# Output projection and shared down projection of an attention + mixture-of-experts layer: plain 4-byte products in place of products of rounded high and low parts

**Profiler page.** One profiled execution on the slowest core, in us unless ns is written; L12 is line 12 of the kernel. 1 busy time (PEld: TensorE's weight loads), 2 busy tenths in 40 slices (PEclk: granted clock), 3 DMA queues, 4 the chain that ended last, 5 costly groups with the idle time before them and its releaser, 6 DMA issues.

```text
span 525.6 us, 9844 instructions
## 1 busy us (share of the span) xinstructions
PE 461.9 (88%) x3202; PEld 261.0 (50%) x3202; DVE 312.2 (59%) x859; ACT 352.7 (67%) x548; POOL 185.6 (35%) x243
## 2 busy tenths in 40 slices
PE   1496999999999999999999997997797899999981
PEld 1484333233323333333334442466685799998871
DVE  6977336733395313743157676587976466666646
ACT  3246889998998989989987775754151355555520
POOL 3632012016678033671212034017065044444410
PEclk9969799999999999999999998999798799999996
DMA  7131105443892539623359703056125333444268
GB/s 205 32 80 46 27 19 162 119 98 102 198 341 65 116 93 304 199 78 82 100 152 360 297 22 101 2 125 178 39 82 161 82 111 113 124 128 124 82 217 293
DMA packets 61243, 69.09 MB, mean 131 GB/s; under 512 B 12259, under 2 KB 53443, under 8 KB 60579
## 3 DMA queue, kind: packets, MB, share of 16 engines
q1 hardware_dynamic: 57371, 58.21, 39.0%
q0 software_dynamic: 3408, 9.34, 5.0%
q10 hardware_dynamic: 416, 0.92, 0.7%
HBM read 32.68 MB, written 26.22 MB: 112 GB/s over the span
## 4 chain that ended last, share of the span: by engine, by line
PE 57%; DVE 15%; ACT 10%; issue 7%; DMA 3%; POOL 2%; SPq 2%; another core or an unknown queue 1%; ACTq 0%; DVEq 0%; POOLq 0%
PE ps L1640 17%; PE ps L1620 11%; ACT prob L823 10%; PE ps L1824 8%; PE ps L1843 4%; PE ps L1766 3%; PE ps L1676 2%; PE ps L1560 2%; PE ps L1847 2%; PE ps L1815 2%; PE ps L1833 2%; PE ps L1581 2%; DVE y_sb L1503 1%; DVE stats L1222 1%; PE ps L1649 1%
## 5 line engine op out<-in xcount | busy, mean ns | idle before, releaser
L823 ACT ACTIVATE prob<-ps 128x1024 f32<-128x1024 f32 (+3 forms) x320 | 259.2, 921 | 37.5 <-PE ps L1620 31.5
L1640 PE MATMUL ps<-prob,v_sb 128*32 128x512 f32 (+3 forms) x1280 | 151.7, 547 | 2.0 <-POOL prob L664 2.0
L1620 PE MATMUL ps<-qk 64*128 64x512 f32 (+3 forms) x640 | 118.8, 433 | 15.0 <-ACT prob L823 11.1
L664 POOL TENSOR_SCALAR_AFFINE_SELECT prob<-prob 128x512 f32<-128x512 f32 x64 | 46.5, 731 | 182.1 <-ACT prob L823 182.0
L1620 PEld LDWEIGHTS ps<-qk 64*128 64x128 f32 x640 | 52.7, 186 | 110.0 <-ACT prob L823 92.6
L759 POOL DMA_INDIRECT pair_out<-yo,xg x39 | 37.4, 959 | 59.0 <-DVE yo L1483 58.7
L1640 PEld LDWEIGHTS ps<-prob,v_sb 128*32 128x32 f32 x1280 | 25.3, 108 | 46.1 <-issue 32.1
L717 POOL DMA_INDIRECT rows_by_expert<-xs,slots x32 | 31.4, 981 | 26.4 <-ACT xs L838 9.2
L1134 DVE COPY o_sb<-ps 128x512 f32<-128x512 f32 x16 | 11.1, 691 | 47.7 <-PE ps L1640 47.7
L1766 PE MATMUL ps<-x2T,ws 128*128 128x512 f32 (+1 forms) x144 | 36.4, 402 | 0.0
L1824 PE MATMUL ps<-w,xt_hi 128*128 x156 | 33.0, 334 | 0.0
(11 more groups left out here) (199 smaller groups left out, 695.5 us busy)
## 6 DMA issues: line engine op xcount, KB each, us to landing
qk<-qT SPq DMA_DIRECT2D x138, 64.0 KB, 2.1
w_parts<-parts SPq DMA_DIRECT2D x16, 352.0 KB
w<-w_parts SPq DMA_DIRECT2D x2, 2816.0 KB, 14.4
xg<-rows_by_expert SPq DMA_DIRECT2D x39, 129.0 KB
yfin<-pair_out SPq DMA_DIRECT2D x8, 512.0 KB, 8.1
raw<-in_w SPq DMA_DIRECT2D x8, 352.0 KB
w_parts_d<-parts SPq DMA_DIRECT2D x16, 176.0 KB
w_parts<-w_parts_d SPq DMA_DIRECT2D x1, 2816.0 KB
```

The source lines that it names most:

```text
L664: nc.gpsimd.affine_select(out=t, in_=t, compare_op=ALU.is_ge, fill=0.0, base=0, pattern=[[0, HPG], [1, P]], channel_multiplier=-1).then_in ...
L823: nc.scalar.activation(prob[:, u % NPB, 2 * hf:2 * hf + 2, c0:CH], ps[:, b:b + 2, c0:CH], ACT.Exp, scale=SCALE).then_inc(exp_done, 1)
L1620: ins = M(ps[:, 2 * (n % NSB) + h, c0:CH], qk[rows, par, PAIRS, kt * P:(kt + 1) * P], qk[rows, par, hf, j * CH + c0:(j + 1) * CH], start=T ...
L1640: ins = M(ps[VW * h:VW * (h + 1), O_BANK, c0:CH], v_sb[:, kt, :], prob[:, u % NPB, h, c0:CH], start=(kt == 0), stop=(u == LAST_OF[j]), ski ...
```

**Old kernel.**

| what | value |
|---|---|
| device time, median of 3 runs (lowest to highest) | 518.02 us (518.02 to 518.49) |
| the profiled execution's own time, first to last instruction (span) | 525.6 us |
| TensorE busy with products (PE) / loading weights (PEld) | 461.9 us (88%) / 261.0 us (50%) |
| scalar engine (ACT) / vector engine (DVE) / GpSimd (POOL) busy | 352.7 (67%) / 312.2 (59%) / 185.6 us (35%) |
| TensorE's clock, mean granted | 0.955 of full speed |
| chain of work that ended last | PE 57%, DVE 15%, ACT 10%, issue 7% |

**Computes.**

```python
    y = jnp.einsum('bhgqk,bkhd->bqhgd', attn, v).reshape(bsz, seqlen, dim)
    return ternary_linear(rms_norm(y), w_proj)            # x @ w_ternary.T
...
    for e in range(n_experts):
        he = jax.nn.silu(xf @ w1[e]) * (xf @ w3[e])
        out = out + combine[:, e:e + 1] * (he @ w2[e])
    shared = jax.nn.silu(xf @ ws1) * (xf @ ws3) @ ws2
    return (out + shared).reshape(b, s, h)
...
x = x + _L0_attn_ref(_layernorm(x, axis=-1), ...)
x = x + _L0_ffn_ref(_layernorm(x, axis=-1), ...)
```

**Change tried.** The output projection and the shared down projection take F32 operands and are one product each instead of two (projection: high and low part of y) or three (down: high by high, high by low, low by high). The high and low copies of `hid` are gone, y is copied once from PSUM instead of split in two, three of these copies being made by the scalar engine (`COPY_ON_ACT`), and `ws2` is loaded as it is, so its piece of splitting, its store and its scratch tensor are gone. The buffer of `hid` is now freed by the down product that reads it (`down_done`).

```diff
-PIECES = [("shared", k) for k in range(KD)] + [("shared down",)]
+PIECES = [("shared", k) for k in range(KD)]
...
-SPLIT_AT = {(1, 3): 3, (1, 11): 4, (1, 23): 3, (2, 11): 5, (2, 23): 4}
+SPLIT_AT = {(1, 3): 2, (1, 11): 4, (1, 23): 3, (2, 11): 5, (2, 23): 4}
...
-LOW_ON_DVE = (0, 4, 5, 6, 7, 8, 9, 10, 11)
-LOW_ON_POOL = (1, 2, 3)
-HIGH_ON_ACT = (("step", 1, 0), ("step", 0, 2), ("step", 4, 2), ("step", 5, 2), ("step", 1, 3), ("step", 4, 3),
-               ("step", 5, 3))
+COPY_ON_ACT = ((1, 0), (0, 2), (1, 3))
+HIGH_ON_ACT = (("step", 4, 2), ("step", 5, 2), ("step", 4, 3), ("step", 5, 3))
...
-        wpT = sb("wpT", [P, KD, D], F32R)
+        wpT = sb("wpT", [P, KD, D], F32)
...
-        hid_hi = sb("hid_hi", [P, 2, CH], F32R)
-        hid_lo = sb("hid_lo", [P, 2, CH], F32R)
+        sb("hold_attention", [P, 4 * CH], F32)
...
-        yT_hi = sb("yT_hi", [P, KD, CH], F32R, last)
-        yT_lo = sb("yT_lo", [P, KD, CH], F32R, last)
+        yT = sb("yT", [P, KD, CH], F32, last)
...
-        ws2 = sb("ws2", [P, 2, SH, D], F32R)
+        ws2 = sb("ws2", [P, SH, D], F32)
...
# GpSimd
-            hidden_low(1)
             send_rows(1, 0)
             send_rows(1, 1)
-            hidden_low(2)
-            hidden_low(3)
             send_rows(2, 0)
...
# scalar engine
+            def copy_y(n, j):
+
+                use = step_use(n, j)
+                act.wait_ge(x_full, use)
+                nc.scalar.copy(yT[:, n, :], ps[:, bank_of(use), :]).then_inc(x_free, 1)
...
             silu(1)
-            hidden_high(0)
-            hidden_high(1)
             silu(2)
...
             silu(3)
-            high_part(1, 3)
-            hidden_high(3)
+            copy_y(1, 3)
             silu(4)
...
# vector engine
+            def copy_y(n, j):
+
+                if (n, j) in COPY_ON_ACT:
+                    xuse["n"] += 1
+                    return
+                bank = next_bank()
+                V.tensor_copy(yT[:, n, :], ps[:, bank, :]).then_inc(x_free, 1)
...
                 if n >= 2:
-                    dve.wait_ge(hid_hi_ready, n - 1)
-                    dve.wait_ge(*hidden_low_done(n - 2))
+                    dve.wait_ge(down_done, n - 1)
                 V.tensor_tensor(hid[0:r, n % 2, :], sil[0:r, n % 2, :], ps[0:r, 2 + n % 2, :], ALU.mult
                                 ).then_inc(hid_ready, 1)
...
             hidden(1)
-            hidden_low(0)
             take_output(g, 3)
...
             hidden(2)
-            both_parts(0, 3)
+            copy_y(0, 3)
             choose(2)
-            both_parts(1, 3)
+            copy_y(1, 3)
             hidden(3)
...
             weigh(3)
-            hidden_low(5)
             place(3)
...
             hidden(FLAT - 1)
-            hidden_low(FLAT - 1)
             finish(1)
...
# TensorE, steps 2 and 3
-                        i = 0
-                        for part in (yT_hi, yT_lo):
-                            for k in range(KD):
-                                o = (t % 2) * D
-                                ins = M(ps[:, bank, o:o + D], part[:, k, t * P:(t + 1) * P], wpT[:, k, :],
-                                        start=(i == 0), stop=(i == 2 * KD - 1))
-                                i += 1
+                        for k in range(KD):
+                            o = (t % 2) * D
+                            ins = M(ps[:, bank, o:o + D], yT[:, k, t * P:(t + 1) * P], wpT[:, k, :],
+                                    start=(k == 0), stop=(k == KD - 1))
...
# TensorE, down
-                pe.wait_ge(hid_hi_ready, n + 1)
-                for t in range(TPC):
-                    for w in (ws2_hi, ws2_lo):
-                        o = (t % 2) * D
-                        M(ps[:, 4 + t // 2, o:o + D], hid_hi[0:r, n % 2, t * P:(t + 1) * P], w[0:r, m, :],
-                          start=(m == 0 and w is ws2_hi and t % 2 == 0), stop=False, skip_group_check=True)
-                pe.wait_ge(*hidden_low_done(n))
+                pe.wait_ge(hid_ready, n + 1)
                 for t in range(TPC):
                     o = (t % 2) * D
-                    ins = M(ps[:, 4 + t // 2, o:o + D], hid_lo[0:r, n % 2, t * P:(t + 1) * P], ws2_hi[0:r, m, :],
-                            start=False, stop=(m == SH - 1), skip_group_check=True)
+                    ins = M(ps[:, 4 + t // 2, o:o + D], hid[0:r, n % 2, t * P:(t + 1) * P], ws2[0:r, m, :],
+                            start=(m == 0 and t % 2 == 0), stop=(m == SH - 1), skip_group_check=True)
                 ins.then_inc(down_done, 1)
```

More of the change, by code:

```diff
@@ L274, in build @@
         ws = sb("ws", [P, 2, KD, 2, FS], F32R)
-        ws2 = sb("ws2", [P, 2, SH, D], F32R)
+        ws2 = sb("ws2", [P, SH, D], F32)
         w13_hi, w13_lo = w13[:, 0], w13[:, 1]
         ws_hi, ws_lo = ws[:, 0], ws[:, 1]
-        ws2_hi, ws2_lo = ws2[:, 0], ws2[:, 1]
         x2T_hi, x2T_lo = ([x2T[:, NC - 1 - j, h] for j in range(NC)] for h in range(2))
@@ L346, in build @@
         hid_ready = sem("hid_ready")
-        hid_hi_ready = sem("hid_hi_ready")
-        hid_lo_pool = sem("hid_lo_pool")
-        hid_lo_dve = sem("hid_lo_dve")
         down_done = sem("down_done")
@@ L375, in build @@
         ws_d = nc.dram_tensor("ws_parts", (P, 2, KD, 2, FS), F32, kind="Internal").ap()
-        ws2_d = nc.dram_tensor("ws2_parts", (P, 2, SH, D), F32, kind="Internal").ap()
         w2_d = nc.dram_tensor("w2_parts_d", (FH, 2, E, 2, D), F32, kind="Internal").ap()
@@ L423, in pieces_of @@
                         for w in range(2)]
-            if kind == "shared down":
-                return [(shared_rows(m), m * D, (D,), ws2_in[m * P:m * P + shared_rows(m), :],
-                         [ws2_d[0:shared_rows(m), part, m, :] for part in range(2)]) for m in range(SH)]
             if kind == "up":
@@ L447, in parts_stored @@
             return 16 * 2 * sum(len(pieces_of(m)) for m in range(n % NSPLIT, n + 1, NSPLIT))
[L449 to L453, removed]
         block = ctx.enter_context(nc.Block())
@@ L528, in _ @@
                          allow_slow_non_contiguous=True).then_inc(padded, 16)
-            next_pieces(0, 7)
+            next_pieces(0, 6)
             for c in range(NC):
                 move(2, c)
-            next_pieces(7, 10)
+            next_pieces(6, 9)
             sp.wait_ge(padded, 16)
             sp.dma_start(rows_d[E * SEG:ROWS, :], pads_d[E * P:PADS * P, :]).then_inc(padded, 16)
-            next_pieces(10, 16)
+            next_pieces(9, 15)
             for c in range(NC):
                 move(3, c)
-            next_pieces(16, len(PIECES))
+            next_pieces(15, len(PIECES))
             for b in range(NSPLIT):
@@ L547, in _ @@
             sp.dma_start(ws[:].bitcast(F32), ws_d).then_inc(ld_ws, 16)
-            sp.dma_start(ws2[:].bitcast(F32)[:, :, 0:SH - 1], ws2_d[:, :, 0:SH - 1]).then_inc(ld_ws, 16)
-            last_rows = shared_rows(SH - 1)
-            sp.dma_start(ws2[0:last_rows].bitcast(F32)[:, :, SH - 1], ws2_d[0:last_rows, :, SH - 1]).then_inc(ld_ws, 16)
+            whole = (SH - 1) * P
+            sp.dma_start(ws2[:, 0:SH - 1], ws2_in[0:whole, :].rearrange("(m p) d -> p m d", p=P)).then_inc(ld_ws, 16)
+            sp.dma_start(ws2[0:FS - whole, SH - 1], ws2_in[whole:FS, :]).then_inc(ld_ws, 16)
             sp.wait_ge(x_free, step_use(3, 0))
@@ L831, in high_part @@
                     act.wait_ge(sent[1], 16 * 2 * TPC)
-                hi = yT_hi[:, n, :] if n < 2 else x2T_hi[j][:, n - 4, :]
-                nc.scalar.copy(hi, ps[:, bank_of(use), :]).then_inc(high_ready, 1)
+                nc.scalar.copy(x2T_hi[j][:, n - 4, :], ps[:, bank_of(use), :]).then_inc(high_ready, 1)
+            def copy_y(n, j):
+                use = step_use(n, j)
+                act.wait_ge(x_full, use)
+                nc.scalar.copy(yT[:, n, :], ps[:, bank_of(use), :]).then_inc(x_free, 1)
             def second_copy(j):
@@ L853, in _ @@
                 if u == 8:
-                    high_part(1, 0)
+                    copy_y(1, 0)
                 if u == 19:
@@ L857, in _ @@
                 if u == 28:
-                    high_part(0, 2)
+                    copy_y(0, 2)
                 if u == 35:
                     exp_logits(1)
[L862 to L868, removed]
             def silu(n):
@@ L895, in _ @@
             exp_logits(2)
-            hidden_high(2)
             silu(3)
-            high_part(1, 3)
-            hidden_high(3)
+            copy_y(1, 3)
             silu(4)
@@ L904, in _ @@
             high_part(5, 3)
-            hidden_high(4)
-            hidden_high(5)
             exp_logits(3)
@@ L909, in _ @@
             silu(7)
-            hidden_high(6)
-            hidden_high(7)
             pad_rows()
             silu(8)
-            hidden_high(8)
             def tile_high(i):
@@ L947, in _ @@
                 silu(n)
-                hidden_high(n)
         @block.vector
@@ L1241, in both_parts @@
                 bank = next_bank()
```

(20 more changed lines are left out.)

**Predicted.** TensorE was taken as mostly the limit, the vector engine only in short stretches. Terms +2.7 + 0.6 - 2.8 - 0.7 - 1.35 - 0.3 gave -1.85 us, of which 1 us was kept: 517.0 us, between 512.5 and 521.0.

**Effect.** Run time stayed within half a per cent, down by 0.38%.

The changed kernel takes 516.86 us (median of 20 runs, 514.61 to 520.44) against 519.04 us (515.51 to 521.96) for the kernel before, timed beside it: ratio 0.9962, 95% interval 0.9944 to 0.998, about 2.0 us. In a later comparison the ratio was 0.9952 (0.9924 to 0.9981).

The account below looks back on a forecast made before the run.

Parts of the forecast that it names:

- The price of a plain product: On TensorE, one plain full-width product of 256 columns takes 0.43 us, read off the attention's own plain products.
- The way to the other side: Plain products cost 0.55 us each and the 2.8 us before the last chunk isn't recovered: about 521.5 us; slower: 0.30.
- Half an output projection: On TensorE, eight rounded products in 1.15 us become four plain ones in 1.72, +0.57; six halves inside the attention, +3.4.
- The last attention pass: Six half projections on the chain add 3.4 us, less about 0.7 of short waits: +2.7 us.
- Down products ahead of the last routing: Each down product goes from 1.43 to 1.72 us, +0.29; two of them ahead of the last routing, +0.6.
- The 2.8 us before the last chunk's projection: TensorE's 5.07 us wait for the vector engine's low part shrinks; the projection starts 2.5 to 3 us sooner: -2.8.
- The routing stage as a whole: Around the last routing: -2.8 us before the last chunk's projection, another -0.7 in the routing, +0.6 for two down products.
- One microsecond kept back for another wait: Of the summed 1.85 us gain only 1 us was kept, as some of the last routing's gain may meet another wait.
- The tail: At the end the scalar copy and low part, 0.68 + 0.69 us, leave the chain; plain product hides under vector work: -1.35.
- One weight piece less: One weight piece less to split gives perhaps 0.3 us.

**Why the prediction was right in its direction, and where its steps missed.**

The forecast was a gain of about 1 us, 517.0 us; 516.86 us was measured, with a ratio to before of 0.9962 (0.9944 to 0.998), a gain of 2.0 us. That the two times are 0.1 us apart is partly luck: half the gain was forecast, from a median of before (518.02 us, three runs) that was 1.0 us below the later one (519.04, 20 runs). The terms had added up to a gain of 1.85 us; that is near the measured 2.0 because misses on both sides cancel, as the points below show.

The main cause: the change takes side work off the vector engine, the scalar engine and GpSimd that is worth about 4.7 us, and pays 2.2 to 2.8 us of it back to TensorE for plain products. A kernel with the side work gone but the old number of rounded products, which leaves the low parts out of the result, took 513.08 us against 518.25 before (0.9909, 0.9881 to 0.9937); against 0.9962 and 0.9952 for the whole change, the difference is the price. The gain sits with the down projection: plain alone it gave 0.9946 (0.9926 to 0.9966), while the output projection alone cost 1.0064 (1.0038 to 1.009).

One rival was not held apart. TensorE's granted clock, averaged over a run, was 0.961 and 0.963 of full speed for the kernel before in its two later comparisons (37 runs), 0.973 and 0.972 for the changed kernel (32 runs), 0.972 with the down projection alone plain, 0.965 with the output projection alone and 0.969 with the rounded products kept. Among runs of one kernel, a clock higher by 0.01 went with a time lower by 1.9 to 2.4 us, which is as much as the gain. In the profiles some of the extra time at half speed costs nothing (some 4 us of it lie behind TensorE's last product, and 3.4 us ahead of a wait of TensorE in the routing stage); how much of the gain comes by way of the rest is not shown.

- **The price of a plain product: right.** It was read off the attention's own plain products as 0.43 us for 256 columns. The last chunk's eight products took 3.47 us, 0.434 each. The way to the other side, 0.55 us a product, did not come about; the 521.5 us given for it do not follow from the forecast's own terms, by which it would have been about 522.8.
- **Half an output projection: mis-sized.** Four plain products were set at 1.72 us against 1.15 for eight rounded ones, so +0.57. They take 1.92, so +0.77. In a longer row 16 rounded products take 1.95 us, 0.122 each, so eight are 0.98 and the 1.15 held about 0.2 us for getting a short group under way; the plain group has it too, and a net price was compared with a gross one. Six halves are then 4.6 us, not 3.4.
- **The last attention pass: +2.7 us forecast, +3.23 measured** (79.90 to 83.13 us, twice). The plain products cost 4.67 us there, six times 0.77, and the missing low parts gave 1.44 back, more than the 0.7 that was assumed. TensorE was busy for 81.19 of the 83.13 us and the scalar engine for 62.48, so nothing hid the price.
- **Down products ahead of the last routing: right in size.** 1.73 us each was measured, 1.72 forecast.
- **The 2.8 us before the last chunk's projection: the reason failed.** It rested on a wait of 5.07 us and on products at half clock (3.75 us), and both belonged to the one profiled execution. In a second profile of the kernel before, the wait is 1.69 us and the 16 products take 1.95. The projection did start earlier, 19.1 us after the attention in place of 22.2, but at 3.47 us it gives half of that back, a price of 1.5 us that the sum did not hold, and ends only 1.6 us earlier. Either half of the change shortens that wait: with the down projection alone plain the projection began at 20.5 us, as the addition ahead of the last low part of y took 0.43 us and not 1.95 (next point); with the output projection alone plain it began at 18.9, as no low part was left to wait for.
- **The routing stage as a whole, right for another reason.** From the end of the attention to the last chunk's first row transfer a gain of 2.8 + 0.7 - 0.6 = 2.9 us was forecast; 3.5 were measured (45.29 to 41.73 and 41.77 us). Low parts of the vector engine, 0.6 to 0.7 us each, are part of it. The part that was not seen is GpSimd: while it made low parts of `hid`, an addition of the vector engine took 1.95 us in place of 0.42 and a small product 0.94 in place of 0.17, 2.3 us together, both on the chain. With the down projection alone plain both took their usual time, and the statistics behind them began 2.5 us earlier after the attention (24.1 us in place of 26.6). All four profiles with the subtractions have two such held-up operations, 1.9 to 2.3 us together. What this is worth in the changed kernel is less: with three such subtractions put back into it, two operations again took 1.71 and 0.99 us and the stage 43.79 us, but of these 2.0 us about 1.5 came from a half-speed stretch of TensorE's clock and about 0.3 from the hold-up.
- **One microsecond kept back for another wait: such a wait was there, at half the size.** `hid` is now freed by the down product, so the vector engine waits for TensorE ahead of the eighth piece, the tile list and the sum behind it come later, and three down products stand right before the experts. The timeline of the vector engine and of TensorE there, in the changed kernel:

```profile
388.72 0.69 DVE L1322 TENSOR_TENSOR hid<-sil,ps 128x512 f32<-128x512 f32 x1 [2.49 <-PE ps L1726]
...
393.23 1.22 DVE L1328 TENSOR_TENSOR y_sb<-ps,y_sb 128x1024 f32<-128x1024 f32 x1
```

```profile
394.51 7.13 PE L1726 MATMUL ps<-ws,hid 128*128 128x256 f32 x24 [3.15 <-DVE y_sb L1328]
401.48 0.64 PE L1753 MATMUL ps<-ident,xg 128*128 128x128 f32 x4
```

  The experts' first transpose follows the last down product at once. The three products take 7.13 us, not three times 1.73, as the clock stood at half from 395.0 to 398.4 us. From the last row transfers to the first expert product the changed kernel takes 0.45 to 0.48 us longer.
- **The tail: -1.35 us forecast, -0.8 to -0.9 measured** (25.74 to 24.84 and 24.91 us). The copy and the low part did leave the chain; with the down projection alone plain, 1.27 us came of it. In the changed kernel 0.26 us of waiting for the gathered rows took their place, and with the rounded products kept 1.21 us, which left nothing.
- **One weight piece less, -0.3 us forecast: not resolved.** Up to the last pass three profiles with the piece took 262.34 to 263.48 us, five without it 261.18 to 262.89.

The Trainium skill has the hold-up by GpSimd: SBUF — State Buffer, section "Who interferes with whom", says that "a DVE instruction with two SBUF inputs contends with a GpSimd instruction that reads SBUF", and calls the contended port pair an exclusive lock. By that rule the subtractions put back had to hold up such operations; the trace agrees, since the two that were held up have two SBUF inputs, and in the second profile of the kernel before four statistics operations with one input took their usual 1.41 us beside the first low part. In two other profiles an operation with a single tensor input was held up as well (1.33 us in place of 0.17, 1.30 in place of 0.18).

What stays open is why the two halves of the change don't add up (0.9946 x 1.0064 = 1.0010, by the two intervals about 0.998 to 1.004, against 0.9962, 0.9944 to 0.998): the run with the projection alone had 3.4 us of half-speed clock in the attention, worth 1.6 us, but one profile doesn't show that this is regular. In the routing stage the halves overlap and would err the other way (3.2 and 1.6 us saved alone, 3.5 together).

**What to carry to other kernels.**

Replacing a split product by a plain one is a trade: here eight rounded products of 1.15 us became four plain ones of 1.92, and three-part products of 1.43 us became plain ones of 1.73. It pays where the splitting itself stands on the chain (the down projection, -2.8 us), and costs where TensorE is the limit (the output projection inside the attention, +3.3 us); so each product is to be judged by its own stage. Before a wait is put into a sum, look whether a second profile has it, above all when the profiled execution is longer than the timed runs.

**What the runs showed of the hardware.**

- A plain 4-byte product of 256 columns is two records and 0.434 us at the full clock (2.4 GHz), a rounded one 0.122 us in a long row: four plain products cost as much as 14 rounded ones. The Trainium skill, FP8 and Floating Point Precision, section "TensorE Precision Notes", says that true FP32 takes four passes through the array; an estimate by that, if a pass takes one cycle a column (4 x 256 at 2.4 GHz), is 0.427 us, and the trace agrees with 0.434.
- Vector operations of 0.17 to 0.42 us with two operands in SBUF took 0.93 to 1.95 us while GpSimd subtracted (1.05 to 1.32 us); a reciprocal (0.18), statistics (1.41 for four) and a product that reads PSUM (0.62 for four) beside such a subtraction took their usual time. In the first profile of the kernel before, an addition of a constant, with one operand, took 1.33 us in place of 0.17 there, and with the output projection alone plain a comparison with a constant took 1.30 in place of 0.18, so two operands are not the only case.
